# The last attention loop: values projected two heads at a time, the causal mask added on VectorE, all probabilities normalised on ScalarE

## The chip, the cores and the metric

The kernel runs on one core of a Trainium2 chip. The metric is the device time in microseconds (us) of one execution. The profile shows five engines that work side by side and meet by semaphores: TensorE (PE, with its weight loads as PEld), VectorE (DVE), ScalarE (ACT), GpSimd (POOL) and SyncE (SP, which issues the transfers).

## What is computed

The program is two layers, each a cross attention and a feed-forward part, on x of shape (4, 256, 256). The change lies in the attention inside the second layer's feed-forward part: 16 heads of 128, 256 rows per batch, causal. Cut to what matters:

```python
q = (h @ wq + bq).reshape(b, s, H, HD).transpose(0, 2, 1, 3)   # k and v alike
q = q * cos + _rotate_half(q) * sin                             # k alike
scores = jnp.einsum('bhqd,bhkd->bhqk', q, k) / math.sqrt(HD)
scores = jnp.where(causal[None, None], scores, jnp.finfo(jnp.float32).min)
probs = jax.nn.softmax(scores.astype(jnp.float32), axis=-1)
out = jnp.einsum('bhqk,bhkd->bhqd', probs, v)
return out.transpose(0, 2, 1, 3).reshape(b, s, H * HD) @ wo + bo
```

## The kernel before

`layer1_attention` treats 64 heads (4 batches of 16), numbered k = 4n + j. A pass n holds four heads j = 0 to 3; the first and the last pass are written out and the 14 between them are a hardware loop on every engine. One step j of a pass is called a **slot** here. In a slot the engines work on several heads at once: TensorE transposes the probabilities of head k (`prob_turn`), forms the scores of head k+1 (`score`), transposes queries and keys of head k+2 (`turn`), multiplies head k-1 by the output weights (`out_project`), head k by its values (`attend`), and projects head k+4 (`project`).

Every matmul operand is split into two half-precision parts, high and low; a product is three matmuls (`PASSES`). ScalarE writes the high part from PSUM (the `..._hi` functions) and VectorE the low part (`..._lo`).

- `project` alternates matmuls of 256 columns (query and key of one head, L1383) and of 128 columns (its value, L1386). One semaphore `qkv` announces all of it. ScalarE (`v_hi`, L1495) and VectorE (`v_lo`, L1589) then split the value; `raw` (L1582) adds the bias to query and key.
- `score` first writes the mask into the score bank with a matmul of an identity by a mask tile (L1410), once for each half of the rows, and adds the products to it (L1413). The first 128 rows meet 128 keys, the others 256.
- `row_max` (L1614) takes the negated maximum of the two halves; `exponent` (L1509) takes the exponential from PSUM and its row sum; `row_inv` takes the reciprocal (L1622).
- The normalising is divided: ScalarE scales the 128 columns of the first half (`prob_norm`, L1517), VectorE the 256 of the second (L1625), both after the reciprocal. `prob_turn` (L1426) waits for both.
- `rope_sin` (L1599, VectorE) and `rope_cos` (L1717), `rope_sum` (L1724, GpSimd) rotate queries and keys. GpSimd also splits weights of the next stage in slots 0 and 1 (`split_piece`, L1742, L1743, L1746) and adds the residual in slot 2 (L1732).

The order in each engine's queue is the order of its `slots` function. VectorE: `raw`, `v_lo`, `prob_lo` (L1632), `row_max`, `qk_lo` (L1606), `rope_sin`, `row_inv`, `out_lo` (L1638). ScalarE: `v_hi`, `prob_hi` (L1524), `qk_hi` (L1501), `exponent`, `out_hi` (L1531), `prob_norm`, and in slot 0 `group_out` (L1538).

Of the kernel before, what the change touches and what calls it, by code (L numbers as in the profile page):

```python
# [17 lines left out]
ALU = mybir.AluOpType  # L18
# [3 lines left out]
P = 128  # L22
# [73 lines left out]
def _build(nc, io, out, ctx):  # L96
# [34 lines left out]
    causal_bf = sb("causal_bf", [P, P], BF16)  # L131
    neg_max = sb("neg_max", [P, 2, 2])
# [142 lines left out]
    m.ln_turn = ln_turn  # L275
    m.meanvar = meanvar
# [1031 lines left out]
def layer1_attention(nc, m):  # L1308
# [15 lines left out]
    vbuf = [v[:, 512 * i:512 * i + 512].rearrange("p (a t d) -> p a t d", a=2, t=2) for i in range(4)]  # L1324
# [16 lines left out]
    with nc.Block() as block:  # L1341
# [31 lines left out]
        def _(pe):  # L1373
            def project(n, j):
# [27 lines left out]
            def score(n, j):  # L1402
# [26 lines left out]
            def attend(n, j):  # L1429
# [572 lines left out]
```

## Time and profile before

| | |
|---|---|
| median of 3 runs | 855.28 us (852.56 to 855.56) |
| the profiled execution's own time | 853.88 us |
| its span, first to last instruction | 852.1 us |
| mean granted TensorE clock over the span | 0.964 |
| granted TensorE clock from 500 to 740 us | 1.00 |
| the changed loop | from about 457 to 780 us |
| TensorE, VectorE, ScalarE, GpSimd busy in the span | 84%, 85%, 65%, 63% |

Busy shares are means over stages with different limits. The starts of one engine's instructions tell how long a piece of its queue takes; the duration of one reaches beyond the start of the next, as the engines overlap the end of one with the start of another.

### The profile page before, as it was taken

What the parts mean: (1) busy time and instruction counts of PE and PEld (TensorE: products, weight loads), DVE (VectorE), ACT (ScalarE), POOL (GpSimd) and SP (SyncE); (2) the same over time, 40 slices, a digit from 0 to 9 for tenths busy, and PEclk for the clock granted to TensorE, in tenths of its full rate; (3) what the DMA queues carried; (4) which work ended last, traced back from release to release, by engine and by line L of the source; (5) the groups of instructions that cost most, each with busy time, mean ns of one, the idle gap of its engine ahead of it and who ended that gap; (6) DMA issues with size and microseconds to landing.
All of it is one profiled execution on the core that took longest, in us unless ns stands there. A gap on an engine that the chain in (4) does not pass through costs nothing. (4 is left out here: it accounts for less than half of the span.)

```text
span 852.1 us, 26127 instructions
## 1 busy us (share of the span) xinstructions
PE 715.2 (84%) x7477; PEld 597.5 (70%) x7477; DVE 721.1 (85%) x1856; ACT 551.1 (65%) x1683; POOL 533.1 (63%) x660
## 2 busy tenths in 40 slices
PE   2244489999999999999965799999999999994777
PEld 1033477777777777777744688888888888883455
DVE  5988678888888888888867899999999999996687
ACT  4551367887888888778863466766666666664623
POOL 4641256777677777667753877777777777774232
PEclk9998699999999999999997999999999999998789
DMA  8300100000000000000004000000000000000000
GB/s 299 98 1 13 32 2 27 25 25 25 25 25 25 25 25 25 25 25 25 25 26 112 7 9 7 6 6 6 6 6 9 9 6 6 6 7 26 1 26 26
DMA packets 32270, 23.55 MB, mean 28 GB/s; under 512 B 6768, under 2 KB 30448, under 8 KB 31728
## 3 DMA queue, kind: packets, MB, share of 16 engines
q1 hardware_dynamic: 32240, 23.17, 9.4%
q8 instruction: 16, 0.26, 0.1%
q14 instruction: 14, 0.11, 0.0%
HBM read 22.11 MB, written 1.05 MB: 27 GB/s over the span
## 5 line engine op out<-in xcount | busy, mean ns | idle before, releaser
L1383 PE MATMUL ps<-w_fqkv,hT 128*128 (+1 forms) x768 | 141.7, 277 | 5.5 <-DVE vpair L1589 3.9
L1386 PE MATMUL ps<-w_fqkv,hT 128*128 (+1 forms) x768 | 136.3, 222 | 0.0
L1717 POOL TENSOR_TENSOR rope_a<-qk_raw,tab_cos 128x512 f32<-128x512 f32 x64 | 81.6, 1274 | 44.2 <-DVE qk_raw L1582 43.0
L1724 POOL TENSOR_TENSOR rope_a<-rope_a,rope_b 128x512 f32<-128x512 f32 x64 | 81.4, 1272 | 34.5 <-DVE rope_b L1599 34.5
L1383 PEld LDWEIGHTS ps<-w_fqkv,hT 128*128 (+1 forms) x768 | 76.0, 99 | 17.2 <-DVE vpair L1589 3.4
L997 ACT ACTIVATE prob<-ps,exp_bias,small 128x192 f32<-128x192 f32 (+1 forms) x128 | 71.2, 560 | 18.3 <-DVE exp_bias L1138 16.3
L1247 POOL TENSOR_TENSOR rope_b<-rope_b 128x256 f32<-128x256 f32 x64 | 46.6, 728 | 50.7 <-DVE rope_b L1122 50.7
L1386 PEld LDWEIGHTS ps<-w_fqkv,hT 128*128 (+1 forms) x768 | 76.0, 99 | 2.3
L888 PE MATMUL ps<-probT,vpair 128*128 128x128 f16 (+1 forms) x768 | 64.1, 233 | 11.6 <-DVE probT L1155 10.2
L888 PEld LDWEIGHTS ps<-probT,vpair 128*128 (+1 forms) x768 | 52.8, 98 | 20.2 <-DVE probT L1155 17.9
L1509 ACT ACTIVATE prob<-ps,neg_max 128x128 f32<-128x128 f32 (+1 forms) x128 | 52.7, 417 | 16.5 <-DVE neg_max L1614 15.5
L1501 ACT ACTIVATE qkT<-ps 128x512 f16<-128x512 f32 x64 | 38.2, 597 | 38.8 <-PE ps L1399 38.7
L861 PE MATMUL ps<-kT,qkT 128*128 (+2 forms) x576 | 63.3, 238 | 0.0
L1599 DVE TENSOR_TENSOR rope_b<-qk_raw,tab_sin 128x512 f32<-128x512 f32 x64 | 60.3, 942 | 0.0
L1582 DVE SCALAR_TENSOR_TENSOR qk_raw<-w_xkv,ps 128x512 f32<-128x512 f32 x64 | 43.7, 683 | 17.9 <-PE ps L1386 15.8
L830 PE MATMUL ps<-w_xq_moe,hT 128*128 (+1 forms) x768 | 55.2, 222 | 0.0
L901 PE MATMUL ps<-w_xo,oT 128*128 (+1 forms) x384 | 53.4, 274 | 2.0 <-DVE oT L1161 0.9
L1452 PE MATMUL ps<-w_fo,oT 128*128 (+1 forms) x384 | 52.4, 273 | 1.1 <-DVE oT L1638 1.1
L830 PEld LDWEIGHTS ps<-w_xq_moe,hT 128*128 (+1 forms) x768 | 48.8, 99 | 1.6
L1134 DVE TENSOR_REDUCE neg_max<-ps 128x1 f32<-128x192 f32 (+1 forms) x128 | 47.9, 416 | 1.8 <-PE ps L861 0.4
L1235 POOL TENSOR_TENSOR small<-small,neg_half 128x2 f32<-128x2 f32 x64 | 45.2, 707 | 5.0
L1161 DVE TENSOR_TENSOR oT<-ps,oT 128x256 f16<-128x256 f32 x64 | 27.2, 425 | 24.4 <-ACT oT L1028 24.4
(230 smaller groups left out, 2254.9 us busy)
## 6 DMA issues: line engine op xcount, KB each, us to landing
w_fo<-in_L_xattn_wq SPq DMA_DIRECT2D x2, 1024.0 KB, 10.7
w_fo<-in_L_xattn_wo SPq DMA_DIRECT2D x2, 1024.0 KB, 5.4
piece<-in_L_ffn_wq SPq DMA_DIRECT2D x16, 128.0 KB, 2.2
piece<-in_L_ffn_wk SPq DMA_DIRECT2D x16, 128.0 KB, 2.3
piece<-in_L_ffn_wv SPq DMA_DIRECT2D x16, 128.0 KB, 2.2
piece<-in_L_ffn_wo SPq DMA_DIRECT2D x16, 128.0 KB, 2.3
piece<-in_L_ffn_we SPq DMA_DIRECT2D x32, 64.0 KB, 1.8
x<-in_x SPq DMA_DIRECT2D x1, 1024.0 KB, 5.7
```

The lines of the kernel that those rows point to most:

```text
L830: last = nc.tensor.matmul(q_rows[j % 2][:, P * t:P * t + P], hT[:, a, c, bass.ds(b * S + t * P, P)], m.w_xq[:, w, c, bass.ds(h * HD, HD)], ...
L861: last = nc.tensor.matmul(bank(2, at, at + width), m.qkT[:, j % 2, a, P * t:P * t + P], m.kT[:, n % 2, w, k0:k0 + width], start=False, sto ...
L888: last = nc.tensor.matmul(ps_o[:, o0:o0 + w_], m.vpair[:, n % 2, a, t], m.probT[:, j % 2, w, p0:p0 + w_], start=(t == 2 and i == 0), stop= ...
L901: last = nc.tensor.matmul(bank(5, 256 * t, 256 * t + 256), m.oT[:, j % 2, a, P * t:P * t + P], m.w_xo[:, w, h], start=(j == 0 and i == 0 a ...
L997: nc.scalar.activation(m.prob[:, j % 2, a0:a1], bank(2, a0, a1), ACT.Exp, bias=m.exp_bias[:, j % 2, t:t + 1], scale=rq[:, j, t:t + 1], acc ...
L1383: nc.tensor.matmul(bank(j % 2, 256 * t, 256 * t + 256), rows, m.w_fqkv[:, w, c, 0:2, bass.ds(h * HD, HD)], start=(c == 0 and i == 0), stop ...
L1386: last = nc.tensor.matmul(bank(2, P * t, P * t + P), rows, m.w_fqkv[:, w, c, 2, bass.ds(h * HD, HD)], start=(c == 0 and i == 0), stop=(c = ...
L1452: last = nc.tensor.matmul(bank(6, 256 * t, 256 * t + 256), m.oT[:, j % 2, a, P * t:P * t + P], m.w_fo[:, w, h], start=(j == 0 and i == 0 a ...
L1509: nc.scalar.activation(m.prob[:, j % 2, a0:a1], bank(4, a0, a1), ACT.Exp, bias=m.neg_max[:, j % 2, t:t + 1], accum_out=m.row_sum[:, j % 2, ...
L1599: nc.vector.tensor_tensor(by_half(m.rope_b[:, j % 2]), by_half(qk_raw[j % 2])[:, :, ::-1, :], m.tab_sin[:].rearrange("p t k (a d) -> p (t ...
L1717: nc.gpsimd.tensor_tensor(m.rope_a[:, j % 2], qk_raw[j % 2], m.tab_cos[:].rearrange("p t k d -> p t (k d)"), ALU.mult).then_inc(s["ra"], 1)
L1724: nc.gpsimd.tensor_tensor(m.rope_a[:, j % 2], m.rope_a[:, j % 2], m.rope_b[:, j % 2], ALU.add).then_inc(s["rope"], 1)
```

## The change

Four edits, all in this attention:

1. `project` keeps query and key and announces them as `qk`. A new `v_project` projects the values of two heads at once, 256 columns, and stands behind `project`: each slot does one of the two halves of the rows. `v_hi` and `v_lo` treat two heads in one instruction of 512 columns and run in slots 0 and 2 alone.
2. The mask matmuls are gone. `row_max` waits on a one-column memset (`max_gate`) and then runs one `tensor_tensor_reduce` for each half: scores plus a mask tile in SBUF, times -1, written to `prob`, with the row minimum as accumulator output. GpSimd builds the mask tile once at the start.
3. `exponent` reads `prob` in SBUF with scale -1 instead of the score bank.
4. The second half's normalising leaves VectorE; `prob_norm` does both halves on ScalarE, and `prob_turn` waits for both of these.

```diff
-                done(pe, s["vlo"], k)
...
-                            nc.tensor.matmul(bank(j % 2, 256 * t, 256 * t + 256), rows,
...
-                            last = nc.tensor.matmul(bank(2, P * t, P * t + P), rows,
-                                                    m.w_fqkv[:, w, c, 2, bass.ds(h * HD, HD)],
...
-                last.then_inc(s["qkv"], 1)
+                last.then_inc(s["qk"], 1)
+
+            def v_project(n, jp, t):
+
+                b, h = n // G, heads(n) + 2 * jp
+                if t == 0:
+                    done(pe, s["vlo"], 2 * n + jp)
+                for c in range(C):
+                    for i, (a, w) in enumerate(PASSES):
+                        last = nc.tensor.matmul(bank(2, 256 * t, 256 * t + 256), hT[:, a, c, bass.ds(b * S + t * P, P)],
+                                                m.w_fqkv[:, w, c, 2, bass.ds(h * HD, 2 * HD)],
+                                                start=(c == 0 and i == 0), stop=(c == C - 1 and i == 2))
+                if t == 1:
+                    last.then_inc(s["v"], 1)
...
-                    nc.tensor.matmul(bank(4, a1 - P, a1), m.ident_bf[:], m.causal_bf[:],
-                                     start=True, stop=False, skip_group_check=True)
...
-                pe.wait_ge(s["norm0"], k + 1)
-                pe.wait_ge(s["norm1"], k + 1)
+                pe.wait_ge(s["norm"], 2 * k + 2)
...
                     if not last:
                         project(n + 1, j)
+                        v_project(n + 1, j // 2, j % 2)
...
-                    nc.scalar.activation(m.prob[:, j % 2, a0:a1], bank(4, a0, a1), ACT.Exp,
+                for t, (a0, a1, _m0) in enumerate(rows_of_scores):
+                    nc.scalar.activation(m.prob[:, j % 2, a0:a1], m.prob[:, j % 2, a0:a1], ACT.Exp, scale=-1.0,
...
-                nc.scalar.activation(m.prob[:, j % 2, 0:P], m.prob[:, j % 2, 0:P], ACT.Copy,
-                                     scale=m.inv_sum[:, j % 2, 0:1]).then_inc(s["norm0"], 1)
+                for t, (a0, a1, _m0) in enumerate(rows_of_scores):
+                    nc.scalar.activation(m.prob[:, j % 2, a0:a1], m.prob[:, j % 2, a0:a1], ACT.Copy,
+                                         scale=m.inv_sum[:, j % 2, t:t + 1]).then_inc(s["norm"], 1)
...
-                    nc.vector.tensor_reduce(m.neg_max[:, j % 2, t:t + 1], bank(4, a0, a1), AX.X, ALU.max,
-                                            negate=True).then_inc(s["max"], 1)
+                nc.vector.memset(m.max_gate[:], 0.0)
+                for t, (a0, a1, m0) in enumerate(rows_of_scores):
+                    nc.vector.tensor_tensor_reduce(m.prob[:, j % 2, a0:a1], bank(4, a0, a1),
+                                                   m.mask[:, m0:m0 + a1 - a0], -1.0, 3e38,
+                                                   ALU.add, ALU.min,
+                                                   m.neg_max[:, j % 2, t:t + 1]).then_inc(s["max"], 1)
...
-                dve.wait_ge(s["inv"], k + 1)
-                nc.vector.tensor_scalar(m.prob[:, j % 2, P:3 * P], m.prob[:, j % 2, P:3 * P],
-                                        m.inv_sum[:, j % 2, 1:2], None, ALU.mult, ALU.add,
-                                        accum_out=m.norm_sum[:, j % 2, 0:1]).then_inc(s["norm1"], 1)
```

VectorE's queue in one slot of the first pass (slot 2, from `out_lo` of one slot to `row_inv` and the normalising of the next), before:

```order
L1638 SCALAR_TENSOR_TENSOR oT<-ps,fcols,oT 128x256
L1582 SCALAR_TENSOR_TENSOR qk_raw<-w_xkv,ps 128x512
L1589 SCALAR_TENSOR_TENSOR vpair<-ps,vpair 128x256
L1632 TENSOR_TENSOR probT<-ps,probT 128x384
L1614 TENSOR_REDUCE neg_max<-ps 128x1 x2
L1606 TENSOR_TENSOR qkT<-ps,qkT 128x512
L1599 TENSOR_TENSOR rope_b<-qk_raw,tab_sin 128x512
L1622 RECIPROCAL inv_sum<-row_sum 128x2
L1625 TENSOR_SCALAR prob,norm_sum<-prob,inv_sum 128x256
```

The same place after the change; ISA rows at L1628 are the two combined operations, each followed by the row that reads its accumulator:

```order
L1648 SCALAR_TENSOR_TENSOR oT<-ps,fcols,oT 128x256
L1595 SCALAR_TENSOR_TENSOR qk_raw<-w_xkv,ps 128x512
L1601 SCALAR_TENSOR_TENSOR vpair<-ps,vpair 128x512
L1642 TENSOR_TENSOR probT<-ps,probT 128x384
L1626 MEMSET max_gate 128x1
L1628 ISA prob,neg_max<-ps,mask 128x128
L1628 ISA neg_max 128x1
L1628 ISA prob,neg_max<-ps,mask 128x256
L1628 ISA neg_max 128x1
L1618 TENSOR_TENSOR qkT<-ps,qkT 128x512
L1611 TENSOR_TENSOR rope_b<-qk_raw,tab_sin 128x512
L1637 RECIPROCAL inv_sum<-row_sum 128x2
```

The normalising (L1625) is gone behind the reciprocal, two reductions have become five rows, and `v_lo` is 512 wide and stands in every second slot.

ScalarE's queue in slot 0 of the last pass, before:

```order
L1495 ACTIVATE vpair<-ps 128x256
L1524 ACTIVATE probT<-ps 128x384
L1501 ACTIVATE qkT<-ps 128x512
L1509 ACTIVATE prob,row_sum<-ps,neg_max 128x128
L1509 ACTIVATE prob,row_sum<-ps,neg_max 128x256
L1531 ACTIVATE oT<-ps,fcols 128x256
L1517 ACTIVATE prob<-prob,inv_sum 128x128
```

And after:

```order
L1509 ACTIVATE vpair<-ps 128x512
L1539 ACTIVATE probT<-ps 128x384
L1516 ACTIVATE qkT<-ps 128x512
L1523 ACTIVATE prob,row_sum<-prob,neg_max 128x128
L1523 ACTIVATE prob,row_sum<-prob,neg_max 128x256
L1546 ACTIVATE oT<-ps,fcols 128x256
L1532 ACTIVATE prob<-prob,inv_sum 128x128
L1532 ACTIVATE prob<-prob,inv_sum 128x256
```

`prob_norm` has become two instructions, and the exponential reads `prob` instead of `ps`.

TensorE's queue in slot 1 of the first pass from `prob_turn` to the first two matmuls of `project`, before:

```order
L1426 MATMUL ps<-const,prob 128x128 x3
L1410 MATMUL ps<-causal_bf,ident_bf 128x128
L1413 MATMUL ps<-qkT 128x128 x3
L1410 MATMUL ps<-causal_bf,ident_bf 128x128
L1413 MATMUL ps<-qkT 128x256 x3
L1399 MATMUL ps<-const,rope_a 128x128 x4
L1452 MATMUL ps<-w_fo,oT 128x256 x6
L1438 MATMUL ps<-probT,vpair 128x256 x3
L1438 MATMUL ps<-probT,vpair 128x128 x3
L1383 MATMUL ps<-w_fqkv,hT 128x256
L1386 MATMUL ps<-w_fqkv,hT 128x128
```

And after, to the end of the slot and one row of the next:

```order
L1436 MATMUL ps<-const,prob 128x128 x3
L1424 MATMUL ps<-qkT 128x128 x3
L1424 MATMUL ps<-qkT 128x256 x3
L1414 MATMUL ps<-const,rope_a 128x128 x4
L1462 MATMUL ps<-w_fo,oT 128x256 x6
L1448 MATMUL ps<-probT,vpair 128x256 x3
L1448 MATMUL ps<-probT,vpair 128x128 x3
L1387 MATMUL ps<-w_fqkv,hT 128x256 x12
L1400 MATMUL ps<-w_fqkv,hT 128x256 x6
L1436 MATMUL ps<-const,prob 128x128 x3
```

The two mask rows are gone; the twelve alternating pairs of the projection have become twelve matmuls and then six, all of 256 columns, so that `qk` is announced six matmuls before the slot ends.

## Rows read from the trace of the kernel before

**Rows 1.** The page: busy us, share of the span, instructions of each engine.

```profile
PE 715.2 (84%) x7477; PEld 597.5 (70%) x7477; DVE 721.1 (85%) x1856; ACT 551.1 (65%) x1683; POOL 533.1 (63%) x660
```

**Rows 2.** Timeline of VectorE from 604 us: start, duration, engine, line, operation.

```profile
605.05 1.09 DVE L1599 TENSOR_TENSOR rope_b<-qk_raw,tab_sin 128x512 f32<-128x512 f32 x1
606.07 0.15 DVE L1622 RECIPROCAL inv_sum<-row_sum 128x2 f32<-128x2 f32 x1
...
606.66 0.08 DVE L1625 DVE_READ_ACCUMULATOR prob<-prob,inv_sum 128x1 f32 x1
...
607.06 0.68 DVE L1582 SCALAR_TENSOR_TENSOR qk_raw<-w_xkv,ps 128x512 f32<-128x512 f32 x1
...
607.99 0.55 DVE L1632 TENSOR_TENSOR probT<-ps,probT 128x384 f16<-128x384 f32 x1
608.45 0.61 DVE L1614 TENSOR_REDUCE neg_max<-ps 128x1 f32<-128x128 f32 x2
609.07 0.69 DVE L1606 TENSOR_TENSOR qkT<-ps,qkT 128x512 f16<-128x512 f32 x1
609.68 0.68 DVE L1599 TENSOR_TENSOR rope_b<-qk_raw,tab_sin 128x512 f32<-128x512 f32 x1
610.28 0.16 DVE L1622 RECIPROCAL inv_sum<-row_sum 128x2 f32<-128x2 f32 x1
...
613.34 0.61 DVE L1614 TENSOR_REDUCE neg_max<-ps 128x1 f32<-128x128 f32 x2
613.87 0.68 DVE L1606 TENSOR_TENSOR qkT<-ps,qkT 128x512 f16<-128x512 f32 x1
...
625.05 0.15 DVE L1622 RECIPROCAL inv_sum<-row_sum 128x2 f32<-128x2 f32 x1
```

**Rows 3.** Timeline of ScalarE from 606 us, same columns.

```profile
606.26 0.41 ACT L1517 ACTIVATE prob<-prob,inv_sum 128x128 f32<-128x128 f32 x1 [0.58 <-DVE inv_sum L1622]
...
607.40 0.49 ACT L1524 ACTIVATE probT<-ps 128x384 f16<-128x384 f32 x1 [0.15 <-PE ps L1426]
...
609.10 0.37 ACT L1509 ACTIVATE prob<-ps,neg_max 128x128 f32<-128x128 f32 x1
...
609.46 0.47 ACT L1509 ACTIVATE prob<-ps,neg_max 128x256 f32<-128x256 f32 x1
...
615.54 0.40 ACT L1517 ACTIVATE prob<-prob,inv_sum 128x128 f32<-128x128 f32 x1 [0.27 <-DVE inv_sum L1622]
615.85 0.58 ACT L1538 ACTIVATE xn<-ps 128x512 f32<-128x512 f32 x1
```

**Rows 4.** Timeline of TensorE from 606.8 us, same columns.

```profile
606.85 0.52 PE L1426 MATMUL ps<-const,prob 128*128 128x128 f32 x3
607.20 0.22 PE L1410 MATMUL ps<-causal_bf,ident_bf 128*128 128x128 bf16 x1
607.26 0.33 PE L1413 MATMUL ps<-qkT 128*128 128x128 f16 x3
...
611.37 0.50 PE L1426 MATMUL ps<-const,prob 128*128 128x128 f32 x3
```

**Rows 5.** Timeline of GpSimd from 604 us, same columns.

```profile
604.33 1.26 POOL L1732 TENSOR_TENSOR h<-h,xn 128x512 f32 x1
...
610.51 1.27 POOL L1724 TENSOR_TENSOR rope_a<-rope_a,rope_b 128x512 f32<-128x512 f32 x1 [1.42 <-DVE rope_b L1599]
612.78 1.27 POOL L1717 TENSOR_TENSOR rope_a<-qk_raw,tab_cos 128x512 f32<-128x512 f32 x1 [1.01 <-DVE qk_raw L1582]
614.01 0.46 POOL L1742 TENSOR_TENSOR xn<-piece,ws_row 128x128 f32<-128x128 f32 x1
...
615.12 0.59 POOL L1746 TENSOR_TENSOR w_xq_moe<-xn,w_xq_moe 128x128 f32 x1 [0.24 <-POOL w_xq_moe L1743]
```

**Rows 6.** Groups by line, 500 to 740 us: count, busy us, mean ns.

```profile
L1614 DVE TENSOR_REDUCE neg_max<-ps 128x1 f32<-128x256 f32 x51 | 21.2, 416 | 0.0
L1589 DVE SCALAR_TENSOR_TENSOR vpair<-ps,vpair 128x256 f16<-128x256 f32 x50 | 20.9, 418 | 0.0
```

More of the change, by code:

```diff
@@ L131, in _build @@
     causal_bf = sb("causal_bf", [P, P], BF16)
+    mask = sb("mask", [P, 4 * P])
+    max_gate = sb("max_gate", [P, 1])
     neg_max = sb("neg_max", [P, 2, 2])
@@ L275, in _build @@
     m.ln_turn = ln_turn
+    m.mask = mask
+    m.max_gate = max_gate
     m.meanvar = meanvar
@@ L1437, in attend @@
                     for i, (a, w) in enumerate(PASSES):
-                        last = nc.tensor.matmul(bank(7, o0, o0 + w_), vbuf[j][:, a, t],
+                        last = nc.tensor.matmul(bank(7, o0, o0 + w_), vbuf[j // 2][:, a, t, j % 2],
                                                 m.probT[:, j % 2, w, p0:p0 + w_], start=first,
@@ L1541, in slots @@
                 for j in range(4):
-                    if not (last and j >= 1):
-                        v_hi(n + (j + 3) // 4, (j + 3) % 4)
+                    if j == 0 or (j == 2 and not last):
+                        v_hi(n + j // 2, (j // 2 + 1) % 2)
                     prob_hi(n, j)
@@ L1583, in raw, with v_lo @@
                                                op1=ALU.add).then_inc(s["raw"], 1)
-            def v_lo(n, j):
-                k = 4 * n + j
-                dve.wait_ge(s["vhi"], k + 1)
-                src = bank(2, 0, 256).rearrange("p (t d) -> p t d", t=2)
-                nc.vector.scalar_tensor_tensor(out=vbuf[j][:, 1], in0=src, scalar=1.0 / WS, in1=vbuf[j][:, 0],
+            def v_lo(n, jp):
+                dve.wait_ge(s["vhi"], 2 * n + jp + 1)
+                hi, lo = (vbuf[jp][:, a].rearrange("p t h d -> p (t h d)") for a in range(2))
+                nc.vector.scalar_tensor_tensor(out=lo, in0=bank(2), scalar=1.0 / WS, in1=hi,
                                                op0=ALU.mult, op1=ALU.subtract).then_inc(s["vlo"], 1)
@@ L1645, in slots @@
                         raw(n + (j + 3) // 4, (j + 3) % 4)
-                    if not (last and j >= 1):
-                        v_lo(n + (j + 3) // 4, (j + 3) % 4)
+                    if j == 0 or (j == 2 and not last):
+                        v_lo(n + j // 2, (j // 2 + 1) % 2)
                     prob_lo(n, j)
@@ L1687, in _ @@
             raw(0, 0)
-            v_lo(0, 0)
             rope_sin(0, 0)
@@ L1691, in _ @@
             raw(0, 1)
-            v_lo(0, 1)
+            v_lo(0, 0)
             rope_sin(0, 1)
@@ L1757, in slots @@
                         rope_sum(n + (j + 3) // 4, (j + 3) % 4)
+            nc.gpsimd.memset(m.mask[:], 0.0).then_inc(s_mask, 1)
+            pool.wait_ge(s_mask, 1)
+            nc.gpsimd.tensor_copy(m.mask[:, 0:128], m.cst("causal")).then_inc(s_mask, 1)
+            nc.gpsimd.tensor_copy(m.mask[:, 384:512], m.cst("causal")).then_inc(s_mask, 1)
             for g in range(2):
```

46 lines of the change are left out of this document (23 added, 23 removed).

## Prediction

> **What bounds the kernel now.** I read the page's busy times first: TensorE and VectorE are both busy 84 to 85% of the span, ScalarE 65% [rows 1], so the page does not say which engine decides. The timelines of one slot of the changed loop do. VectorE starts its reciprocal at 606.07 and, four slots later, at 625.05: 18.98 us for a pass of four heads, 4.75 for one [rows 2]. TensorE starts `prob_turn` at 606.85 and again at 611.37, 4.52 us later, and nothing it waited for was late in that slot [rows 4]: its own work for a head is 4.52. VectorE goes from one reciprocal (606.07) to the next (610.28) in 4.21 [rows 2]. So no engine alone explains 4.75.
>
> What explains it is a closed chain, which the reader can follow across three timelines. Reciprocal 606.07 [rows 2]; ScalarE's normalising starts at 606.26, takes 0.41 [rows 3]; `prob_turn` starts at 606.85 [rows 4]; `prob_hi` at 607.40 [rows 3]; `prob_lo` at 607.99, the reductions at 608.45, `qk_lo` at 609.07, `rope_sin` at 609.68, reciprocal at 610.28 [rows 2]. In steps: 0.19 + 0.41 + 0.18 + 0.55 + 0.59 + 0.46 + 0.62 + 0.61 + 0.60 = 4.21. Each head has to go once round it. VectorE has its own filling for the first part (normalising, `out_lo`, `raw`, `v_lo`), so that queue and chain arrive together at `prob_lo`. In this slot the chain is shorter than TensorE's 4.52 and TensorE decides; in others the chain is longer, because `rope_sin` takes 1.09 instead of 0.68 [rows 2].
>
> Why it does is seen in GpSimd's timeline: its residual ran from 604.33 to 605.59 [rows 5], and `rope_sin` started at 605.05 and needed 0.41 more than the free one. It got going about 0.13 before GpSimd's recorded end. The Trainium skill (SBUF — State Buffer, on contention within the engine side) says that a VectorE instruction with two SBUF inputs and a GpSimd one that reads SBUF exclude each other for a whole instruction; the trace agrees with its 0.41.
>
> **TensorE's part.** The matmuls of a head stream 12 x (256 + 128) = 4608 columns before and 18 x 256 = 4608 after, so I take the projection as unchanged, 0. Fewer weight loads could give a little and are not counted. Each mask matmul holds the stream for 0.06 (607.20 to 607.26 [rows 4]); two per head are 0.12. TensorE's head falls from 4.52 to about 4.40. That is no gain where the chain is longer.
>
> **The normalising.** On VectorE it cost 0.40 of queue (recorded read at 606.66, next start about there; the reciprocal's 0.19 lies before it) [rows 2]. That is freed, and the merged `v_lo` frees a little. But both lie in the part that the path over ScalarE and TensorE covers: from the reciprocal to `prob_lo` VectorE has only `out_lo`, `raw` and half a `v_lo` left, about 0.19 + 0.40 + 0.60 + 0.30 = 1.5, and `prob_lo` can't start before 1.92 even on the old chain. So the 0.40 is worth nothing in time: it becomes idle time ahead of `prob_lo`. On ScalarE the second instruction adds to the chain. A 256-wide exponential takes 0.47 against 0.37 for 128 [rows 3], so a 256-wide scaling takes 0.41 + 0.10 = 0.51, and it starts 0.31 after the first (615.54 to 615.85 [rows 3]). The step from reciprocal to `prob_turn` grows from 0.78 to 0.19 + 0.31 + 0.51 + 0.18 = 1.19: **+0.41** per head.
>
> **The combined reduction.** The trace has no such instruction and no memset inside this loop. From below: the two reductions hold VectorE 0.53 where nothing delays what follows (613.34 to 613.87 [rows 2]); a 256-wide operation that reads PSUM and SBUF and writes SBUF takes 418 ns against 416 for the reduction [rows 6], so the sweep itself costs nothing more; the accumulator read's 0.08 [rows 2] can hide, as the one at 606.66 did. From above: both reads (0.17) and a memset as dear as a whole reciprocal (0.15) in the open are 0.32, and a further start-up for an operation of this kind that I can't see; I let the end go to 0.45. I take 0.07 for the memset and 0.15 for the rest, nearer the low end because the accumulator row of before was hidden: **+0.22**, with 0.07 and 0.45 as bounds. If the memset's wait were met early it would still stand in the queue.
>
> The Trainium skill (VectorE: DVE Perf Modes, Rules for kernel authors) calls `tensor_reduce` the slowest VectorE operation and advises to restructure it. By that rule the replacement would gain. The 416 against 418 ns say that it gains nothing here.
>
> **The chain after.** 1.19 + 0.55 + 0.59 + 0.46 + 0.07 + 0.53 + 0.15 + 0.61 + 0.60 = 4.75, where nothing of GpSimd's is in the way. The exponential stays beside it: both halves and their sums took 0.9 from the end of the maximum and get a little dearer with SBUF as source (the 128-wide scaling 0.41 against 0.37 [rows 3]), which ends about when `rope_sin` does. It is a near tie and adds 0 to 0.05.
>
> Now GpSimd, from the reciprocal on: `rope_sum` starts at +0.23 (610.51 [rows 5]), `rope_cos` behind it at +1.45, and the first piece 1.23 later (612.78 to 614.01), its last operation 1.11 after that and 0.59 long [rows 5]: from +3.79 to +4.38, free for VectorE at about +4.25. `rope_sin` would start at 1.19 + 1.60 + 0.07 + 0.53 + 0.15 + 0.61 = 4.15. So in slots 0 and 1 it waits about 0.10, and the slot is 4.85. In slot 2 the residual ends at 2.68 + 1.26 = 3.94, out of the way, where it cost 0.41 before; slot 3 has nothing. A pass is 2 x 4.85 + 2 x 4.75 = 19.20 against 18.98: +0.22.
>
> **The sum.** 15 passes' worth of steady slots: 15 x 0.22 = +3.3. In the last three slots there is no `rope_sin` to cover the exponential, so all of it shows: 3 x (0.41 + 0.22 + 0.08) = +2.1. At the start one wide `v_lo` replaces three narrow ones in VectorE's queue: about 3 x 0.34 - 0.60 = 0.4 saved (0.34 is the 418 ns [rows 6] less 0.08 of overlap, 0.60 what `raw`'s like holds VectorE), and about 0.2 of it is given back by the first reduction. The mask tile is made while GpSimd waits for the layer norm's statistics: 0. Together 3.3 + 2.1 - 0.2 = **+5.2**. Made against the profiled execution: span 852.1 becomes 857.3, its own time 853.88 becomes 859.1. The median, 855.28, is 1.4 above that execution; I add the same difference to it: 860.5.
>
> **Rivals.**
> 1. *The combined reduction is dear.* For it: an operation unknown to this trace, two in a row, each with a read, all on the chain. At 0.45 instead of 0.22 all four slots are about 4.98: 4 x 0.23 - 0.2 = 0.7 a pass more, and at 0.65 it is 1.5 more. That gives 871 to 884; I put this case at 876.
> 2. *The bubbles close: faster.* The second scaling costs less than I say, or `rope_sin` comes free of GpSimd's last operation. Its price: without any block and with 0.07 for the reduction a slot is 4.60, a pass 18.40, -0.58, so -8.7 + 1.5 over the loop: 848. It decides once the chain is below 4.75 in all slots; against it is the arithmetic of the overlap, 4.15 against 4.25.
> 3. *TensorE decides, much faster.* If the chain were not closed as I draw it, a head would cost TensorE's 4.40, with about 0.4 more in slot 0 for register work between the matmuls: 18.0 a pass, -15 + 1: 841. For it: `qk` is announced six matmuls earlier, so `raw` is never late again. Against it: `raw` is not on the chain above.
> 4. *Nothing comes of it.* Added chain and vanished collisions cancel: 854 to 857.
>
> The chip's clock is a smaller risk: with TensorE idle some 0.4 of each slot, the granted clock could fall from the 1.00 that it has in this stretch. Nothing of this size of gap lowered it before, so I leave it out.
>
> **How the numbers follow.** Forecast (+1 to +9 around +5.2): 0.42. Rival 1: 0.20. Rival 2: 0.20. Rival 3: 0.07. Rival 4: 0.11. A measurement of this kernel can tell 0.5%, 4.3 us, from no change. The forecast's own range, 856 to 865, is about two thirds slower by that bound and one third the same. Slower: 0.28 + 0.20 = 0.48; the same: 0.14 + 0.10 + 0.03 (from rival 2) = 0.27; faster: 0.17 + 0.07 + 0.01 = 0.25. The range goes from below rival 2 to rival 1: 845 to 876, leaving out the dearest reduction and rival 3.
>
> **What would show it.** Right: `prob_turn` waits for ScalarE's scaling in every slot, 0.3 to 0.5 us; VectorE is idle ahead of `prob_lo`, waiting for ScalarE's `prob_hi`; the waits of `raw` for TensorE are gone; `rope_sin` is short in slot 2; a pass takes 19.0 to 19.4 us. Wrong: a pass near 18.0 with TensorE without gaps (rival 3), or the two combined operations holding VectorE for more than 0.8 us (rival 1).

## Result, and the profile after: faster by 0.55%

The changed kernel takes 849.65 us (median of 4 runs, 849.10 to 850.94), the kernel before 855.02 (4 runs, 852.56 to 855.56). The ratio is 0.9945, interval 0.9923 to 0.9967. The forecast was 860.5, slower by 5; the time lies inside the range 845 to 876, but the sign is wrong.

The page of the changed kernel, against [rows 1]:

```profile
PE 707.0 (83%) x6965; PEld 578.0 (68%) x6965; DVE 683.8 (81%) x1888; ACT 570.1 (67%) x1715; POOL 537.8 (63%) x663
```

VectorE lost 37 us of work and TensorE 8, ScalarE gained 19: the work moved as the change says. That is still no statement on time. The timeline of VectorE from 600.9 us, over the same queue as [rows 2] (start, duration, engine, line, operation, and in brackets the idle time before with its releaser):

```profile
601.61 0.16 DVE L1637 RECIPROCAL inv_sum<-row_sum 128x2 f32<-128x2 f32 x1
...
603.76 0.56 DVE L1642 TENSOR_TENSOR probT<-ps,probT 128x384 f16<-128x384 f32 x1 [0.65 <-ACT probT L1539]
604.25 0.28 DVE L1628 CUSTOM_DVE_ANT_0 prob<-ps,mask 128x128 f32<-128x128 f32 x1
604.27 0.06 DVE L1626 MEMSET max_gate<- 128x1 f32 x1
604.46 0.08 DVE L1628 DVE_READ_ACCUMULATOR2_ANT neg_max<- 128x1 f32 x1
604.46 0.42 DVE L1628 CUSTOM_DVE_ANT_0 prob<-ps,mask 128x256 f32<-128x256 f32 x1
604.80 0.69 DVE L1618 TENSOR_TENSOR qkT<-ps,qkT 128x512 f16<-128x512 f32 x1
605.41 0.68 DVE L1611 TENSOR_TENSOR rope_b<-qk_raw,tab_sin 128x512 f32<-128x512 f32 x1
606.01 0.16 DVE L1637 RECIPROCAL inv_sum<-row_sum 128x2 f32<-128x2 f32 x1
...
607.28 0.69 DVE L1595 SCALAR_TENSOR_TENSOR qk_raw<-w_xkv,ps 128x512 f32<-128x512 f32 x1 [0.37 <-issue]
608.01 0.69 DVE L1601 SCALAR_TENSOR_TENSOR vpair<-ps,vpair 128x512 f16<-128x512 f32 x1
608.62 0.55 DVE L1642 TENSOR_TENSOR probT<-ps,probT 128x384 f16<-128x384 f32 x1
...
610.85 0.16 DVE L1637 RECIPROCAL inv_sum<-row_sum 128x2 f32<-128x2 f32 x1
```

Slots without a pair of values (1 and 3) take 606.01 - 601.61 = 4.40 us, those with one (0 and 2) 4.84. A pass is 18.48 against 18.97. In slots 0 to 3 it is 4.84, 4.40, 4.84, 4.40 against 5.07, 4.98, 4.71, 4.21: the saving is all in slots 0 and 1 (-0.81), and slots 2 and 3 lost 0.32. The combined reductions, from 604.25 to the next start at 604.80, hold VectorE 0.55, and the memset and the accumulator's readings are hidden. ScalarE's timeline for the same stretch, against [rows 3]:

```profile
601.80 0.80 ACT L1532 ACTIVATE prob<-prob,inv_sum 128x128 f32<-128x128 f32 x2
603.24 0.49 ACT L1539 ACTIVATE probT<-ps 128x384 f16<-128x384 f32 x1 [0.64 <-PE ps L1436]
...
607.38 0.60 ACT L1509 ACTIVATE vpair<-ps 128x512 f16<-128x512 f32 x1 [0.38 <-PE ps L1400]
607.88 0.48 ACT L1539 ACTIVATE probT<-ps 128x384 f16<-128x384 f32 x1
```

and TensorE's, against [rows 4]:

```profile
602.66 0.55 PE L1436 MATMUL ps<-const,prob 128*128 128x128 f32 x3
...
607.09 0.52 PE L1436 MATMUL ps<-const,prob 128*128 128x128 f32 x3
```

In the slot without values `prob_hi` starts 0.58 after `prob_turn` (602.66 to 603.24). With values it starts 0.79 after it (607.09 to 607.88), since the wide `v_hi` stands ahead of it; then the wide `v_lo` makes `prob_lo` 0.74 late instead of 0.52. The 0.21 and the 0.22 together are the 0.44 between the two kinds of slot.

What VectorE waits for, 500 to 740 us (total us, times, longest): the only line of before, then two of the lines of after:

```profile
DVE qk_raw L1582 <- PE ps L1386: 13.5, 25, 0.6
```

```profile
DVE probT L1642 <- ACT probT L1539: 16.0, 26, 0.8
DVE qk_raw L1595 <- issue: 4.9, 13, 0.4
```

The only wait of the old kernel, `raw` for the end of the projection, is gone. The 0.37 that is left ahead of `raw` once a pass holds nothing up: `v_lo` behind it starts as the wide `v_hi` ends (607.38 + 0.60). TensorE's idle time ahead of two lines in the same stretch (total us, times), `prob_turn` (L1436), then `attend` (L1448):

```profile
  ACT prob L1532: 7.6, 27
```

```profile
  DVE probT L1642: 8.0, 26
```

Each comes in every other slot, 0.3 us long: `prob_turn` waits for the scaling in one kind of slot, `attend` for `prob_lo` in the other. The old kernel had both waits too, each in two slots of a pass and 0.2 us long:

```profile
PEld ps L1426 <- ACT prob L1517: 5.4, 26, 0.2
PEld ps L1438 <- DVE probT L1632: 4.5, 25, 0.2
```

**The end of the loop.** The last reciprocal comes 7.4 us earlier (767.21 against 774.65), the end only 4.8 (spans 847.3 and 852.1). The windows of before, then of after (stretch, its us, then busy us of PE, PEld, DVE, ACT, POOL, granted clock, DMA share, GB/s):

```profile
760.00:782.00 22.00, 13.69 (x137) 11.43 (x135) 15.54 (x43) 12.15 (x35) 9.98 (x12) 0.96 0.00 1
```

```profile
760.00:782.00 22.00, 10.59 (x74) 7.56 (x71) 12.35 (x42) 8.48 (x24) 8.24 (x9) 0.71 0.08 25
```

and the last `prob_turn`, `attend` and `out_project` in TensorE's timelines, before and after:

```profile
775.44 0.52 PE L1426 MATMUL ps<-const,prob 128*128 128x128 f32 x3 [1.57 <-ACT prob L1517]
...
777.13 0.67 PE L1438 MATMUL ps<-probT,vpair 128*128 128x256 f16 x6 [0.51 <-DVE probT L1632]
778.88 0.83 PE L1452 MATMUL ps<-w_fo,oT 128*128 128x256 f16 x6 [1.09 <-DVE oT L1638]
```

```profile
768.28 0.55 PE L1436 MATMUL ps<-const,prob 128*128 128x128 f32 x3 [1.96 <-ACT prob L1532]
...
770.01 1.14 PE L1448 MATMUL ps<-probT,vpair 128*128 128x256 f16 x6 [0.27 <-DVE probT L1642]
772.23 1.46 PE L1462 MATMUL ps<-w_fo,oT 128*128 128x256 f16 x6 [1.09 <-DVE oT L1648]
```

Six matmuls of one form take 0.83 us at the 2.4 GHz level, and 1.46 at 1.2 GHz. From the last reciprocal to this `out_project` it is 5.02 us instead of 4.23. Of these 0.79 us, 0.28 lie ahead of `prob_turn` (1.07 instead of 0.79), the second scaling; 0.04 between `prob_turn` and `attend`; and 0.47 behind the start of `attend`, whose own matmuls took 1.14 instead of 0.67 at the lower clock. The slow matmuls of `out_project` add 0.63, and 18 of 512 columns some 19 us later, where the clock comes back in both kernels, take 4.79 instead of 4.04 (+0.75). So 0.3 of the 2.6 us that are given back after the last reciprocal are the dearer chain, and 1.85 go with the clock.

TensorE was idle for 1.96 us ahead of the last `prob_turn`, where it had been 1.57. That gap alone does not decide. The same two rows of the kernel with everything but the pairs (below), then of the changed kernel with the normalising divided again (below):

```profile
764.77 0.55 PE L1432 MATMUL ps<-const,prob 128*128 128x128 f32 x3 [1.96 <-ACT prob L1523]
...
768.24 0.83 PE L1458 MATMUL ps<-w_fo,oT 128*128 128x256 f16 x6 [1.09 <-DVE oT L1642]
```

```profile
761.01 0.52 PE L1437 MATMUL ps<-const,prob 128*128 128x128 f32 x3 [1.68 <-ACT prob L1532]
...
764.93 1.46 PE L1463 MATMUL ps<-w_fo,oT 128*128 128x256 f16 x6 [1.09 <-DVE oT L1654]
```

The first has the gap of 1.96 and keeps the higher level; the second, without the second scaling, has 1.68 and loses it. That the change brought the loss of the clock is not shown.

### The profile page after: what moved, and what is told of

Its sections match the earlier page's. It is cut to its first block and busy times, and to the rows that moved or that the text cites. A ratio compares the mean times of both kernels' runs of the same rounds, so it can differ in the third digit from the quotient of the medians.

```text
span 847.3 us, 25036 instructions
## 1 busy us (share of the span) xinstructions
PE 707.0 (83%) x6965; PEld 578.0 (68%) x6965; DVE 683.8 (81%) x1888; ACT 570.1 (67%) x1715; POOL 537.8 (63%) x663
## 5 line engine op out<-in xcount | busy, mean ns | idle before, releaser
L1387 PE MATMUL ps<-w_fqkv,hT 128*128 (+1 forms) x768 | 97.3, 277 | 1.5 <-DVE hT L247 1.5
L1387 PEld LDWEIGHTS ps<-w_fqkv,hT 128*128 (+1 forms) x768 | 72.6, 99 | 12.0 <-DVE hT L247 1.9
L1523 ACT ACTIVATE prob<-prob,neg_max 128x128 f32<-128x128 f32 (+1 forms) x128 | 57.2, 448 | 24.9 <-DVE neg_max L1628 23.9
L1642 DVE TENSOR_TENSOR probT<-ps,probT 128x384 f16<-128x384 f32 x64 | 35.4, 553 | 23.0 <-ACT probT L1539 23.0
L1400 PE MATMUL ps<-w_fqkv,hT 128*128 (+1 forms) x384 | 53.0, 275 | 0.0
L1532 ACT ACTIVATE prob<-prob,inv_sum 128x128 f32<-128x128 f32 (+1 forms) x128 | 51.2, 447 | 0.7 <-DVE inv_sum L1637 0.6
L1009 ACT ACTIVATE prob<-prob,inv_sum 128x192 f32<-128x192 f32 x64 | 29.0, 453 | 28.0 <-DVE inv_sum L1149 28.0
```

The costliest lines, as they stand in the source:

```text
L1387: last = nc.tensor.matmul(bank(j % 2, 256 * t, 256 * t + 256), hT[:, a, c, bass.ds(b * S + t * P, P)], m.w_fqkv[:, w, c, 0:2, bass.ds(h * ...
L1400: last = nc.tensor.matmul(bank(2, 256 * t, 256 * t + 256), hT[:, a, c, bass.ds(b * S + t * P, P)], m.w_fqkv[:, w, c, 2, bass.ds(h * HD, 2 ...
L1523: nc.scalar.activation(m.prob[:, j % 2, a0:a1], m.prob[:, j % 2, a0:a1], ACT.Exp, scale=-1.0, bias=m.neg_max[:, j % 2, t:t + 1], accum_out ...
L1532: nc.scalar.activation(m.prob[:, j % 2, a0:a1], m.prob[:, j % 2, a0:a1], ACT.Copy, scale=m.inv_sum[:, j % 2, t:t + 1]).then_inc(s["norm"], 1)
```

## Experiments

All times are medians, and ratios are against runs of the kernel before on the same chip, whose medians were 854.4 to 855.3. "Slots" are reciprocal to reciprocal in slots 0 to 3, and a pass is their sum (the kernel before: 5.07, 4.98, 4.71, 4.21; 18.97). A difference between two of these kernels is one of medians; taken from the ratios it can come out 1 us or so apart, so a difference of about 1 us can't be told from nothing.

### One part at a time

The change has three parts: values in pairs with `qk` announced before them; the mask on VectorE with the combined reduction; the normalising on ScalarE alone.

```diff
 def prob_norm(n, j):   # ScalarE; VectorE's scaling is taken out
-    nc.scalar.activation(m.prob[:, j % 2, 0:P], ..., scale=m.inv_sum[:, j % 2, 0:1]).then_inc(s["norm0"], 1)
+    for t, (a0, a1) in enumerate(((0, 128), (128, 384))):
+        nc.scalar.activation(m.prob[:, j % 2, a0:a1], ..., scale=m.inv_sum[:, j % 2, t:t + 1]).then_inc(s["norm"], 1)
```

> The kernel before with the fourth edit alone: ScalarE scales both halves of the probabilities. Theory A (a closed chain from reciprocal to reciprocal decides wherever it is longer than TensorE's work, 4.5 us a head): the step from the reciprocal to prob_hi was 1.33 us before and 1.63 after, so 0.30 is added in about three of four slots, 0.6 to 0.9 us a pass of four heads, 9 to 14 us in all: about 866. Theory B (TensorE's work decides, and the gain of the full change is the 0.12 us of mask matmuls a head): nothing, 855. Theory C (the gain comes from the values in pairs and the earlier signal for query and key): nothing or a small loss, 855 to 858.

**859.83, ratio 1.0070 (1.0042 to 1.0097): slower.** Slots 5.07, 5.00, 4.68, 4.50. The dear slots did not move; the short slot grew by 0.29, where theory A had 0.30 in three of four slots and 866. The last gaps grew from 3.93 to about 4.23.

```diff
 # row_max, VectorE, for both halves; the two mask matmuls are gone
-    nc.vector.tensor_reduce(m.neg_max[:, j % 2, t:t + 1], bank(4, a0, a1), AX.X, ALU.max, negate=True)
+    nc.vector.tensor_tensor_reduce(m.prob[:, j % 2, a0:a1], bank(4, a0, a1), m.mask[:, m0:m0 + a1 - a0],
+                                   -1.0, 3e38, ALU.add, ALU.min, m.neg_max[:, j % 2, t:t + 1])
```

> The kernel before with the second and third edit alone: the mask is added by the combined reduction on VectorE and the exponential reads SBUF. Theory A: the two combined operations hold VectorE 0.55 us against 0.53 to 0.62, so the chain is unchanged and only the slots that TensorE decides gain 0.12 each, two of four: 0.25 a pass, 4 us in all, about 851. Theory B: all slots gain 0.12, 7.5 us, about 847.5, which is more than the full change gave. Theory C: nothing, 855.

**854.19, ratio 0.9994 (0.9980 to 1.0008): the same.** Slots 5.03, 4.96, 4.72, 4.15, a pass 18.87. The forecast +0.22 a head of the combined reduction does not show, and of TensorE's 0.12 a head only 0.10 a pass.

```diff
-    last.then_inc(s["qkv"], 1)        # project: one signal behind query, key and value
+    last.then_inc(s["qk"], 1)         # project: 12 matmuls of query and key
+def v_project(n, jp, t): ...          # 6 matmuls of 256 columns, two heads; s["v"] behind the second
```

> The kernel before with the first edit alone: values projected and split two heads at a time, query and key announced on their own (the mask tile is still built at the start, unused). Theory A: the wide split adds about 0.44 us to every second slot as it did in the full change, and the earlier start of raw takes GpSimd's work out of rope_sin's way, which saves up to 0.3 to 0.4 in three slots of four: between 850 and 858, about 854. Theory B: nothing, 855. Theory C: the whole gain, 850 or less.

**845.19, ratio 0.9880 (0.9856 to 0.9903): faster.** Slots 4.80, 4.40, 4.77, 4.29, a pass 18.26. This part alone brings nearly twice what the whole change does. The forecast had it at nothing in the passes. (This kernel does not build the mask tile, although its expectation says so.)

In the full change, the normalising alone is set back to the divided form (the reverse of the first diff):

> The changed kernel with the fourth edit undone: VectorE scales the 256 columns of the second half again. Theory A: the even slots (4.84 us) lose up to 0.30, the odd ones (4.40) stay, because there TensorE's work is 4.40 as well: 0.4 to 0.6 us a pass, 6 to 9 us, about 842. Theory B: nothing, 850. If VectorE's queue were the limit it would be slower, about 855.

**842.59, ratio 0.9852 (0.9828 to 0.9876).** Slots 4.84, 4.40, 4.72, 4.10. The time is near theory A's 842, but by other slots: slot 0 did not move, and slots 2 and 3 lost 0.12 and 0.30. The normalising on ScalarE costs 849.65 - 842.59 = 7.1 us in the full change, and 5 on the old kernel.

### The wide value pieces

```diff
-    nc.scalar.activation(vbuf[jp][:, 0]..., bank(2), ...).then_inc(s["vhi"], 1)                           # once a pair
+    nc.scalar.activation(vbuf[jp][:, 0, t]..., bank(2, 256 * t, 256 * t + 256), ...).then_inc(s["vhi"], 1)  # every slot
```

`v_lo` is halved alike, and `v_project` announces each half.

> The changed kernel with the values of two heads split in two instructions of 256 columns, one in every slot, in place of one of 512 in every second slot. Theory A: the even slots' extra 0.44 us goes, since a 256-wide split ends before the transposed probabilities arrive; the odd ones may gain a tenth. About 0.7 us less a pass, 10 us: 840. Theory B: nothing, 850.

**841.64, ratio 0.9854 (0.9833 to 0.9876).** Slots 4.69, 4.39, 4.55, 4.40, a pass 18.03. The two wide pieces of 0.60 and 0.69 in the even slots cost 8 us.

> The changed kernel with the normalising divided again and the values split by halves in every slot: both parts that showed on the chain are taken off it. TensorE's work is then the floor: 4.40 in three slots and 4.69 in slot 0, 17.9 us a pass against 18.03 for the halves alone and 18.06 for the divided normalising alone: about 839. If the two gains added in full, 834.

**841.00, ratio 0.9836 (0.9820 to 0.9852)**, a pass 17.96. With the wide pieces gone the divided normalising adds 0.6 by the medians and 1.5 by the ratios, whose intervals overlap: far from the 7.1 that it was worth beside them. That the chain has room once TensorE's own work is nearly the slot is my reading.

### Is it a chain? The same operation at two places

```diff
 # row_max, ahead of the memset:
+    nc.vector.tensor_reduce(m.spare_out[:, 0:1], m.mask[:, 0:256], AX.X, ALU.max)
```

> The changed kernel with one more reduction of 256 columns of the mask tile on VectorE in each slot, ahead of the memset of row_max: 0.33 us of queue between prob_lo and the reciprocal. Theory A (closed chain): all of it shows in every slot, 64 x 0.33 = 21 us: 871. Theory B (TensorE's work decides): it shows only where VectorE is later than TensorE, a few us: under 856.

**863.60, ratio 1.0100 (1.0076 to 1.0125)**: +14 on the full change, two thirds of theory A's 21. Slots 5.04, 5.00, 4.71, 4.72, a pass 19.47. TensorE's idle time ahead of `prob_turn` (L1439), 500 to 740 us, against the 7.6 us of the full change:

```profile
  ACT prob L1535: 33.7, 74
```

```diff
 # row_inv, behind the reciprocal:
+    nc.vector.tensor_reduce(m.spare_out[:, 0:1], m.mask[:, 0:256], AX.X, ALU.max)
```

> The changed kernel with the same extra reduction, but right behind the reciprocal, where VectorE waits for ScalarE anyway. Theory A: VectorE has 0.26 us of idle time right there and 0.5 more ahead of prob_lo in the odd slots, but in the even slots v_lo ends the way to prob_lo: 0 in the odd slots, 0 to 0.1 in the even ones: 849 to 853. If VectorE's total work decided, it would cost as much as in front of row_max: 871.

**849.61, ratio 0.9942 (0.9919 to 0.9965)**: 0.0, with the slots unchanged. One 0.34 us operation costs 14 us on one side of the reciprocal and nothing on the other. So in the full change the chain from `prob_lo` to the reciprocal decides for the most part, and VectorE's queue behind the reciprocal does not. A slot grew by 0.25 on average instead of 0.34: in the slots with values +0.20 and -0.13, in the others +0.60 and +0.32. I did not follow that exchange further.

### The collisions with GpSimd

The old kernel with weight pieces cut to 8 columns, so that GpSimd's pieces don't meet `rope_sin`. The rest of those weights is left out.

```diff
-    w, scale, full = m.piece[:, j, 0:P], m.ws_row[:, 0:P], piece_full
+    w, scale, full = m.piece[:, j, 0:8], m.ws_row[:, 0:8], piece_full[:, 0:8]
```

> The kernel before with GpSimd's splitting of the next stage's weights cut from 128 columns to 8 (the rest of these weights is left out, so the expert part works on unset weights). Theory A: GpSimd no longer holds rope_sin up in slots 0 and 1 (0.28 us each); slot 0 (5.07 us) is partly TensorE's register work and keeps some of it: 0.3 to 0.5 us a pass, 5 to 8 us, about 849. If collisions with GpSimd were not part of the slots' length: nothing, 855.

**854.42, ratio 0.9996 (0.9982 to 1.0010): the same.** Slots 4.79, 4.98, 4.97, 4.21. `rope_sin` takes 0.68 in slots 0 and 1, where it took 0.96. Slot 0 lost its 0.28, slot 1 lost nothing, and slot 2 is 0.26 longer; the waits of `raw` grew from 13.5 us to 19.4. The collisions with the weight pieces were not what the pass hung on. The one with the residual is still there (`rope_sin` 1.25 in slot 2, where it took 1.09), so this run puts no price on that.

### The early signal alone

The old kernel; only the order of the 24 projection matmuls changes, and `raw` waits for the first twelve.

```diff
         last = nc.tensor.matmul(bank(j % 2, 256 * t, 256 * t + 256), rows, ...)     # 12 of query and key
+last.then_inc(s["qk"], 1)
+for t in range(2): ...                                                              # then 12 of value
-    dve.wait_ge(s["qkv"], k + 1)      # raw
+    dve.wait_ge(s["qk"], k + 1)
```

> The kernel before with the order and the signal of the first edit only: project runs its 12 matmuls for query and key first and announces them, then the 12 of 128 columns for the value of one head. Theory D (half of the first edit's 10 us is the early signal: raw no longer waits for TensorE, so prob_lo comes on time in the slots behind a long one; the other half is that 256 columns cover the register work between matmuls in slot 0, where 24 matmuls took 2.37 us and 18 take 2.03): the signal's half only, 5 us, about 849.5. Theory E (all of it is TensorE's register work): nothing or a loss, 855 to 857. Theory F (all of it is the early signal): 845.

**840.90, ratio 0.9839 (0.9822 to 0.9856): faster by 14 us**, more than any of the theories had. No other kernel here is clearly faster; two others have the same ratio within their intervals. Slots 4.59, 4.42, 4.72, 4.30, a pass 18.03. TensorE's timeline and its window from 500 to 740 us:

```profile
603.29 0.50 PE L1431 MATMUL ps<-const,prob 128*128 128x128 f32 x3
...
605.82 1.47 PE L1383 MATMUL ps<-w_fqkv,hT 128*128 x12
607.13 0.83 PE L1391 MATMUL ps<-w_fqkv,hT 128*128 x12
607.80 0.50 PE L1431 MATMUL ps<-const,prob 128*128 128x128 f32 x3
```

```profile
500.00:740.00 240.00, 240.00 (x2718) 224.54 (x2716) 231.26 (x586) 170.09 (x493) 189.34 (x201) 1.00 0.03 7
```

`prob_turn` comes every 4.51 us in every slot, TensorE is busy for all of the 240 us, and the view of waits has no line of it. The projection takes 607.80 - 605.82 = 1.98. The Trainium skill (TensorE: Matmul & The Clock Gate, "Wait — 56ns, not 53.3ns?") gives each matmul its columns at 2.4 GHz and 2.5 ns; twelve of 256 and twelve of 128 come to 12 x (109.2 + 55.8) = 1.98 by that, and the trace agrees. In the old kernel's long slot the same matmuls took more:

```profile
613.48 0.67 PE L1438 MATMUL ps<-probT,vpair 128*128 128x256 f16 x6
614.01 0.28 PE L1383 MATMUL ps<-w_fqkv,hT 128*128 x1
614.14 0.23 PE L1386 MATMUL ps<-w_fqkv,hT 128*128 x1
614.27 0.28 PE L1383 MATMUL ps<-w_fqkv,hT 128*128 x1
614.44 0.23 PE L1386 MATMUL ps<-w_fqkv,hT 128*128 x1
...
616.38 0.50 PE L1426 MATMUL ps<-const,prob 128*128 128x128 f32 x3
```

616.38 - 614.01 = 2.37, with the first starts 0.13 to 0.17 apart, where 0.11 and 0.06 in turn are usual. The link to `raw` is read in VectorE's rows around that slot:

```profile
611.94 0.69 DVE L1582 SCALAR_TENSOR_TENSOR qk_raw<-w_xkv,ps 128x512 f32<-128x512 f32 x1 [0.58 <-PE ps L1386]
...
612.87 0.55 DVE L1632 TENSOR_TENSOR probT<-ps,probT 128x384 f16<-128x384 f32 x1
...
614.47 0.96 DVE L1599 TENSOR_TENSOR rope_b<-qk_raw,tab_sin 128x512 f32<-128x512 f32 x1
...
616.92 0.69 DVE L1582 SCALAR_TENSOR_TENSOR qk_raw<-w_xkv,ps 128x512 f32<-128x512 f32 x1 [0.50 <-PE ps L1386]
```

`raw` waits for the end of the projection, so `v_lo` and `prob_lo` behind it are late, and `attend` at 613.48 has waited for `prob_lo`. That closes a second chain, through TensorE: `raw` 611.94, `prob_lo` 612.87, `attend` 613.48, projection 614.01, `prob_turn` 616.38, the next `raw` 616.92. In steps: 0.93 + 0.61 + 0.53 + 2.37 + 0.54 = 4.98.

What a whole pass lost can be added up from TensorE's starts. From `prob_turn` to `prob_turn` the old kernel takes 4.71, 4.52, 5.01 and 4.73 (602.14, 606.85, 611.37, 616.38, 621.11), 0.93 more than 4 x 4.51. Of this 0.39 is the long projection, 0.34 two waits of `prob_turn` for the scaling, and 0.18 two waits of `attend` for `prob_lo`. The early signal took all of it away.

Why the projection itself takes longer is open. It is so in slot 0 alone: in slot 1 `attend` had waited for `prob_lo` as well, and the matmuls behind it start at the usual distances:

```profile
618.98 0.27 PE L1383 MATMUL ps<-w_fqkv,hT 128*128 x1
619.08 0.22 PE L1386 MATMUL ps<-w_fqkv,hT 128*128 x1
```

My reading is that register work at the start of a pass of the loop (L1383, loop indices) can't be done ahead of its matmuls when the sequencer stood at that wait. The number of register operations a head is the same in both kernels (310 on 53 heads, 295 on 51), but no run isolates them.

A rival is left: the early start of `raw` also takes GpSimd's work out of the way of `rope_sin`, which took 0.96, 0.96, 1.09 and 0.68 in slots 0 to 3 of the old kernel and 0.76, 0.68, 0.81 and 0.68 in this one. The run with the early signal and the mask on VectorE (below) speaks against it: there `rope_sin` takes 0.92, 0.89, 1.13 and 0.68, nearly as in the old kernel, and the pass is 17.96.

### Pairs without the early signal

```diff
 # the paired kernel, with qk announced by v_project's last matmul
-    last.then_inc(s["qk"], 1)         # project
-    if t == 1:
-        last.then_inc(s["v"], 1)
+    last.then_inc(s["qk"], 1)         # v_project
```

> The first edit alone, as in the run with the values in pairs, but query and key announced by the last matmul of v_project, so that raw starts when the whole projection is done, as before. Theory D: it keeps the half from the wider matmuls and loses the other: about 850. Theory E: 845, as the run with the early signal. Theory F: 855.

**855.20, ratio 1.0006 (0.9996 to 1.0017): the same as before.** VectorE's waits:

```profile
DVE qk_raw L1598 <- PE ps L1399: 14.9, 38, 0.6
```

The waits of `raw` are back, and the 10 us of the paired kernel are gone. Against the paired kernel (845.19) only the signal has moved, and it is worth 10 us. The new order of the matmuls, query and key first, and the pairing with its fewer instructions and weight loads are still in this kernel and together bring nothing. In the kernel with narrow matmuls order and signal came together, 14 us, and no run parts them.

### Put together

The early signal with the mask on VectorE (the diffs of these two experiments):

> The kernel with the order and signal alone (values still one head at a time, 840.9 us, TensorE without a gap at 4.51 us a head) and the mask on VectorE besides. If TensorE's queue is now the floor, the two mask matmuls give their 0.11 to 0.12 us in every slot: 64 x 0.115 = 7 us: 834. On the kernel before the same edit gave 0.7 us. If the chain over VectorE closes first (it stood at 4.15 to 4.30 in the slots without a wait): less than 3 us, 838 to 841.

**841.94, ratio 0.9835 (0.9813 to 0.9858): no better than the early signal alone.** The theory by which TensorE's queue is the floor had 834, the one by which VectorE's chain closes first 838 to 841. TensorE's 0.12 a head was freed but hardly used: slots 4.70, 4.40, 4.72, 4.15, a pass 17.96. In slot 2 `rope_sin` meets the residual, as in the old kernel (1.09) and less so with the early signal alone (0.81). VectorE's and GpSimd's timelines:

```profile
618.65 1.13 DVE L1605 TENSOR_TENSOR rope_b<-qk_raw,tab_sin 128x512 f32<-128x512 f32 x1
```

```profile
617.96 1.27 POOL L1743 TENSOR_TENSOR h<-h,xn 128x512 f32 x1
```

Over 500 to 740 us the median `rope_sin` of this kernel is 0.89 long, where a free one is 0.68.

The whole change but the pairs (early signal, mask on VectorE, normalising on ScalarE):

> The full change with its pairs of values undone: order and early signal, mask on VectorE, both halves normalised on ScalarE, values one head at a time. Theory: the pairs cost what v_hi and v_lo of 512 columns add in the even slots (4.84 against 4.40), the normalising adds 0.30 to a chain of 4.15, which comes to 4.45 and just meets TensorE's 4.40: 4 x 4.45 = 17.8 a pass against 18.48 of the full change: 849.6 - 11 = 839. If the normalising costs the same 5 to 7 us as in the two other places it was tried: 840.

**842.73, ratio 0.9852 (0.9833 to 0.9870)**, a pass 18.03, where 839 or 840 was expected: the pairing costs 849.65 - 842.73 = 6.9 us within the full change. The normalising costs 842.73 - 841.94 = 0.8 here, within what these runs can tell from nothing.

## Why the prediction was wrong, step by step

- **The step that failed: the early signal.** The prediction freed `raw` of its wait and put that at nothing, since "`raw` is not on the chain". It is not on the chain in the slot that was drawn (4.21). In the next one, the longest (5.07), it is: it starts 0.58 late, `prob_lo` behind it comes 2.59 after the reciprocal (610.28 to 612.87) instead of 1.92, `attend` waits, and the projection takes 2.37 instead of 1.98. The early signal, with the order of matmuls that it needs, is worth 14 us, and without it pairs are worth 0 (855.20). Rival 3 named it and got 0.07. The prediction had already read that TensorE's own head (4.52) is longer than this slot (4.21); it did not ask where VectorE then stands and waits for the difference, which is at `raw` in the next slot.
- **The longer slots.** The prediction put them down to `rope_sin` alone. In slot 0, 0.86 longer than the drawn one, that is only 0.28 (0.96 instead of 0.68). The late `prob_lo` is 0.67, and the reductions behind it hold 0.08 less.
- **Values in pairs, taken as 0.** They cost 0.44 in each even slot, as `v_hi` stands ahead of `prob_hi`, and `v_lo` ahead of `prob_lo`. The halves gave 8 us back, leaving them unpaired 6.9. The prediction counted "half a `v_lo`" as an average and missed that the whole one falls in one slot, and ScalarE's not at all.
- **The combined reduction, +0.22 (0.07 to 0.45).** Measured 0.55 for both, against 0.53 for the two old reductions in a free slot [rows 2]: +0.02, below the low bound. The memset too is hidden. Alone, the part was the same within 0.2%. By the rule of the Trainium skill quoted in the prediction (VectorE: DVE Perf Modes, Rules for kernel authors) that `tensor_reduce` is the slowest operation, its replacement should have gained. It gained nothing: 0.55 against 0.53.
- **The normalising, +0.41 a head.** The right sign and a real cost, mis-sized: reciprocal to `prob_hi` went from 1.33 to 1.63, +0.30. Both scalings together take 0.80, as supposed (0.31 + 0.51); but `prob_turn` starts 0.06 behind their end (601.80 + 0.80 to 602.66), not the 0.18 of the old chain. There it had waited for VectorE's half too, which ended last (606.66 + 0.08 = 606.74 [rows 2], ScalarE's at 606.67 [rows 3]). Alone it costs 5 us, in the full change 7.1, and where `raw` and the values are out of the way 0.8. The prediction had one price for all three. VectorE's freed 0.40 was indeed worth nothing: `prob_lo` waits for ScalarE, 16.0 us in 26 waits, and an operation put into the freed place costs 0.
- **The chain after, 4.75.** In the odd slots 1.63 + 0.52 + 0.49 + 0.55 + 0.61 + 0.60 = 4.40; the terms missed by -0.11, -0.07, +0.03, -0.20. In the even slots 4.84, which is near the forecast 4.85 for another reason: hardly a collision with GpSimd (the median `rope_sin` is 0.68) but the values.
- **The collisions.** `rope_sin` is short in slot 2, as forecast, and in all the others. Their price in the old kernel was read wrongly: taking those with the weight pieces away gained nothing (854.42), and 17.96 a pass was reached with all of them in place.
- **The last slots, +2.1.** Gaps of 4.33 and 4.35 against 3.93 and 3.94, and 0.32 more behind the last reciprocal: +1.1. **The clock, left out:** some 1.85 more, in the tail, where the old kernel's gaps were 1.23 and 1.57 and the changed one's 1.73 and 1.96. "Nothing of this size of gap" was said of the steady slots; the tail was not looked at. Whether the longer gaps brought it is open, as shown above.
- **The sum.** +5.2 was forecast. It came to -0.7 at the start, 15 x -0.49 = -7.4 over the passes, +0.8 in the last gaps and +2.6 behind them: -4.7, against -4.8 between the spans. The runs give the same in another order. The early signal brings 855 to 840.90, the mask on VectorE makes it 841.94, the normalising on ScalarE 842.73, the pairs 849.65. And without the signal the parts are +4.9, -0.7 and +0.4 (859.83, 854.19, 855.20), together about 859.6, near the 860.5 that was forecast. No run has the whole change without the signal, so this last sum is argued and not shown.
- **Signs named ahead.** `prob_turn` was to wait for ScalarE in every slot, 0.3 to 0.5 us: it did in every other one, 0.28 (7.6 us in 27 waits), and had done so for 0.2 in the old kernel. VectorE was to be idle ahead of `prob_lo`: so in the slots without values, 0.56 to 0.65. The waits of `raw` for TensorE were to go, and did. A pass was to take 19.0 to 19.4, and took 18.48. The combined operations were to hold less than 0.8 us, and did.

Rival 2, "the bubbles close", gave the time (848). Its conditions came true: no block of `rope_sin`, a reduction at or below 0.07, a cheaper scaling. But it had 4.60 in all four slots, where 4.84 and 4.40 were measured, and it had the wide pieces and the early signal at nothing. That its time fits is in good part luck.

## What to carry to other kernels

Where the steady state is a closed chain, read every slot of the pass, and ask of each wait what stands behind it in its queue: `raw`, 0.58 and 0.50 us late in two slots of four, set the pass, and the shortest slot does not show it. Order a group of matmuls so that what the longest queue waits for comes first, and announce it there: that alone gained 14 us, where the change of three parts gained 5. And an edit has no price of its own; the same scaling cost 7.1, 5 or 0.8 us in three kernels that differ in what else was late.

## What the runs showed of the hardware

- The combined add and minimum with PSUM and SBUF sources takes 0.28 us for 128 columns and 0.42 for 256, the same as the plain reduction of 256 [rows 6], and the reading of its accumulator (0.08) and a memset (0.06) lie under it.
- TensorE's granted clock fell in the tail after an idle time of 1.96 us behind one of 1.73, and six matmuls went from 0.83 to 1.46 us. The length of the gaps does not decide it alone: another kernel with 1.96 there kept 0.83, and one with 1.68 had 1.46.
- In slot 0 of the old kernel, behind an `attend` that had waited, the projection's matmuls started 0.13 to 0.17 us apart at first, where 0.11 and 0.06 are usual, and 0.39 us was lost in one projection. In slot 1, behind a wait of the same kind, they started as usual.
- VectorE's `rope_sin` takes 0.68 us alone and 1.13 beside GpSimd's residual (the row of the kernel with early signal and mask on VectorE).
